# Other supersteps for sums and squares, another first side job, and the copies of the turned probabilities in another place

## The chip, the cores and the metric

The kernel runs on the 8 cores of one Trainium2 chip. Each core computes 4 of the 32 images by itself; nothing passes between cores. All arithmetic is float32. The time is that of the slowest core in device microseconds, the median of the runs shown. The engines are TensorE (PE, its weight loads shown as PEld), VectorE (DVE), ScalarE (ACT), GpSimd (POOL) and SyncE (SP, which issues most DMAs).

## What is computed

Two layers, each added to its input after a group normalisation over the whole image (32 groups of 6 channels). Layer 0 assigns each pixel to the most similar of four centres, in 8 heads and 4 folds of the image:

```python
val, xq = conv1x1(x, Wv, bv), conv1x1(x, W1, b1)          # 192 -> 256 channels; then split into heads and folds
centers = adaptive_pool(xq); center_values = adaptive_pool(val)
sim = sigmoid(beta + alpha * einsum('bmc,bnc->bmn', normed(centers), normed(xf)))
mask = one_hot(argmax(sim, axis=1)); sim = sim * mask
agg = (einsum('bmn,bnc->bmc', sim, vf) + center_values) / (mask.sum(-1, keepdims=True) + 1.0)
out = conv1x1(einsum('bmn,bmc->bnc', sim, agg), W2, b2)
```

Layer 1 is attention of each pixel over its 7 x 7 neighbours, in 6 heads of 32 channels:

```python
q, k, v = split(conv1x1(x, qkv_w, qkv_b)); q = q * scale; kp, vp = pad(k, 3), pad(v, 3)
attn = stack([einsum('bhdyx,bhdyx->bhyx', q, kp[.., dy:dy+H, dx:dx+W]) for (dy, dx) in 7 x 7])
attn = softmax(attn + bias_table, axis=2)
out = sum over (dy, dx) of attn * vp[.., dy:dy+H, dx:dx+W];  out = conv1x1(out, proj_w, proj_b)
x = x + conv0(group_norm(x));  x = x + conv1(group_norm(x))
```

## The kernel before

An image of 56 x 56 pixels and 192 channels lies in `xbuf` as 96 partitions x 2. Layer 1 works by windows of 8 x 8 queries against their 14 x 14 = 196 keys, in 7 bands of 7 windows. A unit is a window of a band with two heads; a *duo* is two units, and an image has 74 duos. The program is one list of *supersteps* g, the same on every engine, with two duos in each: SS = 37 an image, k = g % 37. "Step k" below means the superstep with that k. The attention of image n runs in g = 37n to 37n + 36; the layer 0 work of image n + 1 runs beside it as *side jobs*, and steps -37 to -1 are the prologue, where the first image's layer 0 runs alone. The last image (g from 111) has nothing of a next image beside it: this is the tail.

What happens in a step, by engine (line numbers of the profile):

- PE: `scores` of g (L1317), `attend` of g - 3 (L1294), `turn` of g - 2: the normalised probabilities of both duos transposed (L1331). Between the two turns stands the first side job of the step, `JOBS[g][0]`; the others follow the second turn. Both turns use the bank psT, so the second waits for the copy of the first. A turn can be a side job itself (`("turn", ...)`): then it has one of the three banks of the side jobs, psX, and waits only until the job three earlier is emptied.
- ACT: copy of the first turn (L657), exponentials of the first duo (L648), every few steps the copy of a finished band's attention into `ochan` (L667, L677), emptying of its first side job, the second turn's copy where `copier(g)` is "act", the exponentials of the second duo with its second side job between them, the rest of its side jobs, and squares of pieces of the next image's input (L683, two a piece).
- DVE: maxima of both duos (L826), urgent moments, the reciprocal of the sums `rden` (L1074) and, in steps where `divider` is "dve", the division by them (L1079), sums of the next image's input (L996), the first side job if it is its own, the second turn's copy (L834) where `copier(g)` is "dve", the other side jobs.
- POOL: the division (L612) in the other steps, in all of the last image, too. The pair of g - 1 is divided in step g and turned in step g + 1.

Side jobs: for layer 1 `qk` (queries and keys of a band, three parts; L1155), `v` (L1163), `proj` (L1169); for layer 0 `shift`, `mean`, `centres`, `spread`, `pixels`, `feat` (L1212), `tok` (transposes, L1218 and L1219), `sums`, `out0` and others. `plan` makes the lists JOBS, `emptier` names the engine that empties a job's bank. `ADDED` and `SQUARED` are the steps in which the quarters of the next image's input are summed (VectorE) and squared (ScalarE). `warm(n)` issues n transposes (L1129) with no use of the result.

## Time and profile before

| | us |
|---|---|
| median of 3 runs | 971.83 (969.62 to 972.47) |
| the profiled execution | 970.02 |
| its span, first to last instruction, on core 6, the slowest | 968.0 |
| spans of the other cores | 962.4 to 967.5 |
| TensorE busy | 897.9 (93%) |
| VectorE busy | 647.3 (67%) |
| ScalarE busy | 603.3 (62%) |
| GpSimd busy | 334.1 (35%) |

The times in the rows below are us from the start of the span, of core 6 unless another is named. A row of a timeline gives the start, the time to the end, the engine and line, what is written and read, and in brackets how long the engine had been idle before and what released it.

### The profile page before, as it was taken

What the parts mean: (1) busy time and instruction counts of PE and PEld (TensorE: products, weight loads), DVE (VectorE), ACT (ScalarE), POOL (GpSimd) and SP (SyncE); (2) the same over time, 40 slices, a digit from 0 to 9 for tenths busy, and PEclk for the clock granted to TensorE, in tenths of its full rate; (3) what the DMA queues carried; (4) which work ended last, traced back from release to release, by engine and by line L of the source; (5) the groups of instructions that cost most, each with busy time, mean ns of one, the idle gap of its engine ahead of it and who ended that gap; (6) DMA issues with size and microseconds to landing.
All of it is one profiled execution on the core that took longest, in us unless ns stands there. A gap on an engine that the chain in (4) does not pass through costs nothing.

```text
span 968.0 us, 28610 instructions; the slowest of 8 cores (962.4 to 968.0 us)
## 1 busy us (share of the span) xinstructions
PE 897.9 (93%) x10800; PEld 609.1 (63%) x10800; DVE 647.3 (67%) x2229; ACT 603.3 (62%) x1987; POOL 334.1 (35%) x244
## 2 busy tenths in 40 slices
PE   1898889999999999999999999999999999999997
PEld 1566556666665656676666665666667575766664
DVE  5475487655866787656776667956685667566674
ACT  4262387556567668556667668665665756666675
POOL 4131024277522022366633012337642202333343
PEclk8699999999999999999999999999999999999999
DMA  8104212120222222212214041212024031122241
GB/s 181 36 10 106 45 36 54 42 66 19 55 64 54 69 63 69 55 32 54 51 28 88 23 115 32 60 35 56 8 49 80 16 72 33 47 56 63 55 88 30
DMA packets 58863, 53.16 MB, mean 55 GB/s; under 512 B 10196, under 2 KB 55960, under 8 KB 58728
## 3 DMA queue, kind: packets, MB, share of 16 engines
q1 hardware_dynamic: 57380, 50.64, 22.8%
q8 instruction: 87, 1.43, 0.7%
q10 hardware_dynamic: 1348, 0.71, 0.4%
q14 instruction: 48, 0.39, 0.2%
HBM read 31.11 MB, written 20.28 MB: 53 GB/s over the span
## 4 chain that ended last, share of the span: by engine, by line
PE 75%; DVE 7%; ACT 7%; issue 5%; DMA 3%; POOL 1%; SPq 1%; ACTq 0%; DVEq 0%; POOLq 0%
PE bank L1331 13%; PE bank L1212 11%; PE bank L1155 10%; PE bank L1317 9%; PE bank L1169 8%; PE bank L1294 7%; PE bank L1163 6%; PE bank L1270 3%; ACT prob L648 3%; ACT probT L657 2%; ACT sq L683 2%; DMA xbuf<-in_x 2%; PE bank L1239 1%; DVE msc L826 1%; DVE probT L834 1%
## 5 line engine op out<-in xcount | busy, mean ns | idle before, releaser
L648 ACT ACTIVATE prob<-msc,nmx 128x196 f32<-128x196 f32 x588 | 263.4, 451 | 18.4 <-DVE nmx L826 10.2
L612 POOL TENSOR_TENSOR prob<-prob,rden 128x784 f32<-128x784 f32 x85 | 127.0, 1495 | 372.8 <-DVE rden L1074 372.8
L657 ACT ACTIVATE probT<-bank 112x512 f32<-112x512 f32 x208 | 123.8, 595 | 191.7 <-PE bank L1331 191.4
L826 DVE CUSTOM_DVE_ANT_0 msc<-bank,bmask 128x196 f32<-128x196 f32 x588 | 177.1, 356 | 63.4 <-PE bank L1317 61.6
L1331 PE MATMUL bank<-id_s,prob 128*112 128x128 f32 x1176 | 183.2, 280 | 13.5 <-ACT probT L657 12.5
L1331 PEld LDWEIGHTS bank<-id_s,prob 128*112 128x112 f32 x1176 | 125.8, 134 | 67.5 <-issue 52.4
L580 POOL TENSOR_TENSOR nrm<-nrm,nhalf 112x16 f32<-112x16 f32 x46 | 134.7, 2944 | 67.6 <-DVE nrm L1013 67.6
L1155 PE MATMUL bank<-xband,qk_s 96*128 96x448 f32 x336 | 139.7, 540 | 0.0
L1317 PE MATMUL bank<-kpad,qwin 32*64 32x196 f32 x2352 | 132.9, 336 | 2.0 <-DVE nmx L826 1.2
L1212 PE MATMUL bank<-wq,xtok 97*112 97x288 f32 x448 | 123.3, 415 | 3.4 <-ACT vst L711 1.7
L1294 PE MATMUL bank<-probT,vring 112*32 112x64 f32 (+1 forms) x4704 | 101.7, 223 | 13.3 <-DVE probT L834 8.9
L648 ACT ACTIVATION_READ_ACCUMULATOR prob<-msc,nmx 128x1 f32 x588 | 112.8, 192 | 0.0
L1317 PEld LDWEIGHTS bank<-kpad,qwin 32*64 32x64 f32 x2352 | 74.4, 129 | 60.2 <-issue 47.2
L1294 PEld LDWEIGHTS bank<-probT,vring 112*32 112x32 f32 (+1 forms) x4704 | 75.1, 109 | 58.5 <-issue 43.9
L1212 PEld LDWEIGHTS bank<-wq,xtok 97*112 97x112 f32 x448 | 78.1, 180 | 35.6 <-issue 7.9
L1169 PE MATMUL bank<-ochan,pt_s 128*128 128x448 f32 x224 | 93.6, 541 | 1.0 <-ACT ochan L677 1.0
L914 DVE SCALAR_TENSOR_TENSOR xbuf<-bank,cols,xbuf 96x448 f32<-96x448 f32 x56 | 38.1, 680 | 74.3 <-PE bank L1169 74.3
L1163 PE MATMUL bank<-vt_s,xband 97*112 97x192 f32 x448 | 85.1, 334 | 0.5 <-DVE xband L804 0.3
L834 DVE COPY probT<-bank 112x512 f32<-112x512 f32 (+1 forms) x88 | 59.2, 673 | 35.0 <-PE bank L1331 34.8
L722 ACT ACTIVATE sq<-bank 112x256 f32<-112x256 f32 x112 | 42.7, 382 | 62.8 <-PE bank L1212 61.7
L683 ACT ACTIVATE sq<-xbuf,nshift 96x784 f32<-96x784 f32 x64 | 60.5, 946 | 34.1 <-DVE nshift L934 22.4
L571 POOL TENSOR_SCALAR xtok<-xbuf,rstd,nmr 97x224 f32<-97x224 f32 (+1 forms) x84 | 49.5, 604 | 92.2 <-DVE xT L958 86.4
(139 smaller groups left out, 1069.3 us busy)
## 6 DMA issues: line engine op xcount, KB each, us to landing
vring<-value_map SPq DMA_DIRECT2D x256, 73.5 KB
value_map<-vst SPq DMA_DIRECT2D x56, 168.0 KB
out<-xbuf SPq DMA_DIRECT2D x56, 168.0 KB, 2.1
xbuf<-in_x SPq DMA_DIRECT2D x12, 672.0 KB, 5.9
xbuf<-in_x SPq DMA_DIRECT2D x4, 336.0 KB, 7.2
mask_scratch<-in_table SPq DMA_DIRECT2D x48, 1.5 KB
wq<-in_w1t ACTq DMA_DIRECT2D x2, 192.0 KB
mask_scratch<-bmask SPq DMA_DIRECT2D x1, 294.0 KB
```

Source lines behind the costliest of these rows:

```text
L580: nc.gpsimd.tensor_tensor(q, q, nhalf[0:TOK, 0:1].broadcast_to([TOK, 16]), ALU.pow).then_inc(s_root.sem, 1)
L612: nc.gpsimd.tensor_tensor(four, four, rden[:, k % 2, :, None].broadcast_to([128, 4, NK]), ALU.mult)\
L648: last = nc.scalar.activation(prob[:, n % PROBS, j, 0:NK], msc[:, n % SCORED, j, :], ACT.Exp, bias=nmx[:, n % SCORED, j:j + 1], scale=-1.0 ...
L657: nc.scalar.activation(probT[:, d % 2, 0:m], turned_bank(img, d)[0:KA, 0:m], ACT.Copy).then_inc(s_trs[d % 2].sem, 1)
L826: last = nc.vector.tensor_tensor_reduce(out=msc[:, n % SCORED, j, :], in0=psS[j][:, NK * (n % 2):NK * (n % 2) + NK], in1=bmask[:, pair, :] ...
L1155: last = mm(ps[:, 0:BAND], qk_s[:, t, 128 * k:128 * k + 128], xband[0:HC, (NBAND * img + b) % 2, t, :], start=(t == 0), stop=(t == 1))
L1163: last = mm(ps[0:TOK, o:o + C], xband[0:KP[t], (NBAND * img + b) % 2, t, q:q + TOK], vt_s[0:KP[t], t, :], start=(t == 0), stop=(t == 1))
L1169: last = mm(ps[:, 0:BAND], pt_s[:, e, HC * t:HC * t + 128], ochan[:, e, :], start=(e == 0), stop=(e == 1))
L1212: last = mm(ps[0:TOK, 0:D0 + HM], xtok[0:KP[t], c % 2, t, TOK * f:TOK * f + TOK], wq[0:KP[t], t, f // 2, HM * (f % 2):HM * (f % 2) + D0 + ...
L1294: last = mm(psO[0 if four else 1][q0:q0 + DH, 64 * c:64 * c + 64], vring[0:p, (STRIPS * img + ub + k) % VRING, c, v:v + DH], probT[0:p, d ...
L1317: last = mm(psS[j][64 * e:64 * e + 64, NK * (d % 2):NK * (d % 2) + NK], qwin[p0:p0 + DH, (NBAND * img + b) % 3, half, c, :], keys, start=T ...
L1331: one = mm_t(ps[0:KA, 256 * j + 128 * k:256 * j + 128 * k + 128], prob[:, (STEPS * img + d) % PROBS, j, KA * k:KA * k + KA], id_s[:, :])
```

## The change

It has these parts. (1) The sums of the four quarters of the next image's input go from steps 1, 2, 3, 6 to 0, 3, 4, 6; the squares, two together in steps 2, 3, 4 and 6 before, get a step each: 1, 1, 2, 3, 4, 4, 5, 6; the job `shift` goes from step 2 to 1. (2) The second turn stands alone, as first side job, also where the list begins with `shift` (step 1 of the second and third images); in steps 26 and 32 of an image and in nine steps of the last it did before. (3) Where a `tok` is first and the second job is none, the two are exchanged (steps 12, 15, 17, 20). (4) The first queries of the third band are emptied by VectorE in every image. (5) `copier` gives step 22 to ScalarE, too. (6) ScalarE copies the second turn before it empties its first side job. (7) In steps with a turn that stands alone VectorE copies the second turn right behind the maxima, before the moments, the reciprocal and the division. (8) The two halves of the last projection that need only the first part of `ochan` are issued before the wait for the second. (9) More warm transposes: 13 in place of 8 ahead of `spread`, 4 ahead of `pixels` and 4 ahead of the first `feat`, for the first image.

```diff
--- before.py
+++ after.py
@@ -84,7 +84,7 @@
 MEAN0, CENTRE, CHUNKS, SUMS, OUT, MEAN1, HEAD = 7, 8, 11, 26, 28, 32, 33
 COSINES, MINIMA, FIRSTS_OF, MASKS = (18, 23), (19, 24), (20, 25), (21, 25)
 
-ADDED, SQUARED = (1, 2, 3, MEAN0 - 1), (2, 3, 4, MEAN0 - 1)
+ADDED, SQUARED = (0, 3, 4, MEAN0 - 1), ((1, 1), (2, 3), (4, 4), (5, MEAN0 - 1))
 FEATS = SUMS - 5 - CHUNKS + 1
 
 BANDS = {2: (1, 4), 3: (5, 9), 4: (10, 14), 5: (15, 20), 6: (21, 25)}
@@ -164,7 +164,10 @@
         for n in range(max(len(own), len(middle))):
             mixed += middle[n:n + 1] + own[n:n + 1]
         jobs[g] = lead + mixed + end
-        if not jobs[g] or jobs[g][0][0] in ("mean", "sums"):
+        if g >= 0 and len(jobs[g]) > 1 and jobs[g][0][0] == "tok" and jobs[g][1][0] != "tok":
+
+            jobs[g][0:2] = jobs[g][1::-1]
+        if not jobs[g] or jobs[g][0][0] in ("mean", "sums", "shift"):
             jobs[g] = alone.get(g, []) + jobs[g]
     return jobs
 
@@ -179,7 +182,7 @@
 def emptier(job):
 
     by = BY[job[0]]
-    if job[0] == "qk" and job[3] == 0 and job[1] == B - 1 and job[2] > 1:
+    if job[0] == "qk" and job[3] == 0 and (job[1] == B - 1 and job[2] > 1 or job[2] == 2):
         return "dve"
 
     if job[0] == "tok" and job[1] == 0:
@@ -212,7 +215,7 @@
 
 def copier(g):
 
-    return "act" if g < SS * (B - 1) and CHUNKS <= g % SS < MEAN1 and g % SS != COSINES[1] - 1 else "dve"
+    return "act" if g < SS * (B - 1) and CHUNKS <= g % SS < MEAN1 else "dve"
 
 
 def for_scalar(g):
@@ -757,11 +760,11 @@
                             some = cosv[:, lo:hi, :].rearrange("p c n -> p (c n)")
                             nc.scalar.activation(some, some, ACT.Exp, bias=NBETA, scale=NA).then_inc(s_e.sem, 1)
 
-                for job in mine[0:1]:
-                    empty(job)
                 if copier(g) == "act":
                     for img, d in turned[1:2]:
                         copy_turned(img, d)
+                for job in mine[0:1]:
+                    empty(job)
                 for img, d in now[1:2]:
                     exponent(img, d, 0)
                 for job in mine[1:2]:
@@ -775,12 +778,13 @@
                     scale_query_bias()
                 if lay:
                     for n, at in enumerate(SQUARED):
-                        if k != at:
-                            continue
-                        if n == 0:
-                            act.wait_ge(s_emp["dve"].sem, EMPTIED["shift", own, 0])
-                        act.wait_ge(s_x[own % 2][n].sem, 16 * (own // 2 + 1))
-                        squares(own, 2 * n, [(0, n), (1, n)])
+                        for t in range(2):
+                            if k != at[t]:
+                                continue
+                            if n == 0 and t == 0:
+                                act.wait_ge(s_emp["dve"].sem, EMPTIED["shift", own, 0])
+                            act.wait_ge(s_x[own % 2][n].sem, 16 * (own // 2 + 1))
+                            squares(own, 2 * n + t, [(t, n)])
                     for n in range(4):
                         if k == OUT + n:
 
@@ -1062,6 +1066,16 @@
                     if d % 2 == 0:
                         dve.wait_ge(s_scores.sem, s_scores.at(img, d // 2 + 1))
                     maxima(img, d)
+                second = duos(g - TURN)[1:2] if copier(g) == "dve" else ()
+
+                def copy_second():
+                    for img, d in second:
+                        copy_turned(img, d)
+
+                by_itself = [job for job in JOBS[g] if job[0] == "turn"]
+                if by_itself:
+
+                    copy_second()
                 urgent = [job for job in JOBS[g] if job[0] == "mean" and job[2] == 1 or job[0] == "shift" and job[2] == 0]
                 for job in urgent:
                     empty(job)
@@ -1087,12 +1101,6 @@
                         dve.wait_ge(s_job.sem, INDEX[job] + 1)
                         chunk(job[2] + 2)
                 own = [job for job in JOBS[g] if emptier(job) == "dve" and job not in urgent]
-                second = duos(g - TURN)[1:2] if copier(g) == "dve" else ()
-
-                def copy_second():
-                    for img, d in second:
-                        copy_turned(img, d)
-
 
                 early = [job for job in own if job == JOBS[g][0]]
                 if early and early[0][0] == "qk" and early[0][3] == 2:
@@ -1100,7 +1108,8 @@
                 else:
                     for job in early:
                         empty(job)
-                    copy_second()
+                    if not by_itself:
+                        copy_second()
                 late = [job for job in own if job not in early]
                 for job in late[0:1]:
                     empty(job)
@@ -1164,9 +1173,19 @@
                                       start=(t == 0), stop=(t == 1))
                 elif kind == "proj":
                     b, t = job[2:]
+                    final = img == B - 1 and b == NBAND - 1
+                    if final and t == 0:
+
+                        other = "proj", img, b, 1
+                        pe.wait_ge(s_on.sem, s_on.at(img, 3 * b + 1))
+                        emptied(ORDERED[INDEX[other] - 3])
+                        for u, tile in ((0, ps), (1, psX[INDEX[other] % 3])):
+                            mm(tile[:, 0:BAND], pt_s[:, 0, HC * u:HC * u + 128], ochan[:, 0, :], start=True, stop=False,
+                               skip_group_check=True)
                     pe.wait_ge(s_on.sem, s_on.at(img, 3 * (b + 1)))
-                    for e in range(2):
-                        last = mm(ps[:, 0:BAND], pt_s[:, e, HC * t:HC * t + 128], ochan[:, e, :], start=(e == 0), stop=(e == 1))
+                    for e in range(1 if final else 0, 2):
+                        last = mm(ps[:, 0:BAND], pt_s[:, e, HC * t:HC * t + 128], ochan[:, e, :], start=(e == 0), stop=(e == 1),
+                                  skip_group_check=final)
                 elif kind == "mean":
                     pe.wait_ge(s_sum.sem, s_sum.at(img, job[2] + 1))
                     mm(ps[0:HC, 0:2], g_s[:, :], ssum[:, :], start=True, stop=True)
@@ -1193,11 +1212,13 @@
                         pe.wait_ge(s_csq.sem, 1)
                         warm(4)
                         pe.wait_ge(s_cn2.sem, 1)
-                        warm(8)
+                        warm(13)
                     pe.wait_ge(s_cunit.sem, s_cunit.at(img, 1))
                     for m in range(2):
                         last = mm_t(ps[:, 16 * m:16 * m + 16], cent[:, 128 * m:128 * m + 128], id_s[0:16, 0:16])
                 elif kind == "pixels":
+                    if img == 0:
+                        warm(4)
                     emptied(("spread", img))
                     for t in range(2):
                         for m in range(2):
@@ -1207,6 +1228,8 @@
                     c, f = job[2:]
                     pe.wait_ge(s_xtok.sem, s_xtok.at(img, c + 1))
                     if c == 0 and f == 0:
+                        if img == 0:
+                            warm(4)
                         emptied(("pixels", img))
                     for t in range(2):
                         last = mm(ps[0:TOK, 0:D0 + HM], xtok[0:KP[t], c % 2, t, TOK * f:TOK * f + TOK],
```

VectorE in the last image, where the second turn stands alone (L826, L830 after: maxima; `rden` is the reciprocal for POOL's division; `probT` the copied turn). Before:

```order
L826 ISA msc,nmx<-bank,bmask 128x196
L826 ISA nmx 128x1
L1074 RECIPROCAL rden<-den 128x4
L834 COPY probT<-bank 112x512
L826 ISA msc,nmx<-bank,bmask 128x196
```

The same place now:

```order
L830 ISA msc,nmx<-bank,bmask 128x196
L830 ISA nmx 128x1
L838 COPY probT<-bank 112x512
L1088 RECIPROCAL rden<-den 128x4
L830 ISA msc,nmx<-bank,bmask 128x196
```

The copy has moved ahead of the reciprocal.

ScalarE in steps 22 and 23 (`prob` are the exponentials of a unit, `ochan` the attention, `qwin` a side job's queries). Before:

```order
L648 ACTIVATE prob,den<-msc,nmx 128x196 x2
L667 ACTIVATE ochan<-bank 128x7x8x8
L702 ACTIVATE qwin<-bank,derived 128x448
L648 ACTIVATE prob,den<-msc,nmx 128x196 x2
L657 ACTIVATE probT<-bank 112x512
L648 ACTIVATE prob,den<-msc,nmx 128x196 x2
L677 ACTIVATE ochan<-bank 64x3x8x8
L677 ACTIVATE ochan<-bank 64x4x8x8
L696 ACTIVATE qwin<-bank,derived 64x4x64
L696 ACTIVATE qwin<-bank,derived 64x3x64
L657 ACTIVATE probT<-bank 112x512
```

And now:

```order
L651 ACTIVATE prob,den<-msc,nmx 128x196 x2
L670 ACTIVATE ochan<-bank 128x7x8x8
L660 ACTIVATE probT<-bank 112x512
L705 ACTIVATE qwin<-bank,derived 128x448
L651 ACTIVATE prob,den<-msc,nmx 128x196 x2
L660 ACTIVATE probT<-bank 112x512
L651 ACTIVATE prob,den<-msc,nmx 128x196 x2
L680 ACTIVATE ochan<-bank 64x3x8x8
L680 ACTIVATE ochan<-bank 64x4x8x8
L660 ACTIVATE probT<-bank 112x512
L699 ACTIVATE qwin<-bank,derived 64x4x64
L699 ACTIVATE qwin<-bank,derived 64x3x64
```

A copy has come to step 22, and the one of step 23 has moved ahead of the queries.

PE in step 17 (L1331 turns, L1218 and L1219 a `tok`, L1155 a `qk`). Before:

```order
L1331 MATMUL bank<-id_s,prob 112x128 x4
L1218 MATMUL bank<-id_s,xtok 112x97
L1219 MATMUL bank<-id_s,xtok 112x96
L1218 MATMUL bank<-id_s,xtok 112x97
L1219 MATMUL bank<-id_s,xtok 112x96
L1331 MATMUL bank<-id_s,prob 112x128 x4
L1155 MATMUL bank<-xband,qk_s 128x448 x2
```

And now:

```order
L1354 MATMUL bank<-id_s,prob 112x128 x4
L1164 MATMUL bank<-xband,qk_s 128x448 x2
L1354 MATMUL bank<-id_s,prob 112x128 x4
L1241 MATMUL bank<-id_s,xtok 112x97
L1242 MATMUL bank<-id_s,xtok 112x96
L1241 MATMUL bank<-id_s,xtok 112x97
L1242 MATMUL bank<-id_s,xtok 112x96
```

The `qk` and the `tok` have changed places around the second turn.

## Rows read from the trace of the kernel before

**Rows 1.** The page, part 1: busy time of each engine, share of the span, instructions.
```profile
PE 897.9 (93%) x10800; PEld 609.1 (63%) x10800; DVE 647.3 (67%) x2229; ACT 603.3 (62%) x1987; POOL 334.1 (35%) x244
```
**Rows 2.** Waits of PE by line and releaser: us in total, times, longest.
```profile
PE bank L1331 <- ACT probT L657: 12.5, 26, 1.1
...
PE bank L1294 <- DVE probT L834: 8.9, 12, 1.3
```
**Rows 3.** Prologue, PE's timeline: start, us, what, [idle before <-releaser].
```profile
26.85 2.79 PE L1129 MATMUL bank<-id_s 128*128 128x128 f32 x12 [1.19 <-DVE csq L1035]
...
34.77 7.14 PE L1212 MATMUL bank<-wq,xtok 97*112 97x288 f32 x16 [0.80 <-DVE wq L954]
...
56.59 4.15 PE L1212 MATMUL bank<-wq,xtok 97*112 97x288 f32 x16
```
**Rows 4.** Prologue of core 7, PE's timeline: the first 16 feature matmuls.
```profile
33.60 5.93 PE L1212 MATMUL bank<-wq,xtok 97*112 97x288 f32 x16 [0.80 <-DVE wq L954]
```
**Rows 5.** Table of windows: PE, PEld, DVE, ACT, POOL busy, granted clock, DMA.
```profile
38.00:39.00 1.00, 1.00 (x3) 0.66 (x3) 0.00 (x0) 0.05 (x1) 0.00 (x0) 0.50 0.03 2
```
**Rows 6.** Steps 2 to 5 of the second image, timelines of PE and ScalarE.
```profile
356.00 0.62 PE L1331 MATMUL bank<-id_s,prob 128*112 128x128 f32 x4 [0.69 <-ACT probT L657]
...
362.70 0.62 PE L1331 MATMUL bank<-id_s,prob 128*112 128x128 f32 x4 [1.08 <-ACT probT L657]
...
373.67 0.62 PE L1331 MATMUL bank<-id_s,prob 128*112 128x128 f32 x4 [0.29 <-ACT probT L657]
...
355.25 0.60 ACT L657 ACTIVATE probT<-bank 112x512 f32<-112x512 f32 x1 [1.79 <-PE bank L1331]
...
358.16 0.90 ACT L696 ACTIVATE qwin<-bank,derived 64x256 f32<-64x256 f32 x2 [0.81 <-PE bank L1155]
```
**Rows 7.** Steps 7 and 12 of the second image, PE and ScalarE.
```profile
384.17 0.62 PE L1331 MATMUL bank<-id_s,prob 128*112 128x128 f32 x4 [0.45 <-ACT probT L657]
...
413.18 0.62 PE L1331 MATMUL bank<-id_s,prob 128*112 128x128 f32 x4 [0.44 <-ACT probT L657]
...
415.34 0.64 ACT L702 ACTIVATE qwin<-bank,derived 128x448 f32<-128x448 f32 x1 [1.43 <-PE bank L1155]
```
**Rows 8.** Steps 23 and 24 of the second image, PE.
```profile
491.07 0.43 PE L1294 MATMUL bank<-probT,vring 112*32 112x64 f32 x16 [0.71 <-DVE probT L834]
...
495.81 0.43 PE L1294 MATMUL bank<-probT,vring 112*32 112x64 f32 x16 [0.59 <-ACT probT L657]
```
**Rows 9.** Steps 32 and 33 of the second image, PE and VectorE.
```profile
548.25 0.43 PE L1294 MATMUL bank<-probT,vring 112*32 112x64 f32 x16 [1.32 <-DVE probT L834]
...
549.37 2.76 PE L1163 MATMUL bank<-vt_s,xband 97*112 97x192 f32 x8
...
552.78 1.54 PE L1163 MATMUL bank<-vt_s,xband 97*112 97x192 f32 x8
...
545.77 0.16 DVE L918 TENSOR_TENSOR off<-bank,nshift 96x2 f32<-96x2 f32 x1 [0.63 <-PE bank L1174]
```
**Rows 10.** The last image, where the second turn stands alone: PE, VectorE, POOL.
```profile
921.65 1.09 PE L1331 MATMUL bank<-id_s,prob 128*112 128x128 f32 x8
...
924.13 1.08 PE L1331 MATMUL bank<-id_s,prob 128*112 128x128 f32 x8
...
929.73 0.72 PE L1294 MATMUL bank<-probT,vring 112*32 112x64 f32 x32 [1.25 <-DMA vring<-value_map]
930.38 1.09 PE L1331 MATMUL bank<-id_s,prob 128*112 128x128 f32 x8
...
922.33 0.17 DVE L1074 RECIPROCAL rden<-den 128x4 f32<-128x4 f32 x1
922.77 0.69 DVE L834 COPY probT<-bank 112x512 f32<-112x512 f32 x1 [0.27 <-PE bank L1331]
...
922.58 1.49 POOL L612 TENSOR_TENSOR prob<-prob,rden 128x784 f32<-128x784 f32 x1 [3.75 <-DVE rden L1074]
```
**Rows 11.** The end: PE's last eight matmuls.
```profile
961.60 3.25 PE L1169 MATMUL bank<-ochan,pt_s 128*128 128x448 f32 x8 [0.98 <-ACT ochan L677]
```

## The prediction

> **What bounds the kernel now.** I began with the page's engine line [rows 1]. TensorE (PE) is busy for 897.9 of 968.0 us, so only its idle time, 70 us, is for sale, and an engine beside it matters where PE waits for it. The waits of PE [rows 2] say who that is once the prologue is over: the copies of the turned probabilities, 12.5 us in 26 waits of the turns on ScalarE's copy and 8.9 in 12 waits of the attends on VectorE's. Both turns of a superstep (step, below) write one bank, psT, so the second waits until the first is copied out, unless the second is a side job with a bank of its own. Then I went to the timelines of the places that the diff touches, on the slowest core, and replayed each with the new order and the durations of its rows.
>
> **The change part by part.**
>
> *Prologue, -3.0.* The first 16 feature matmuls take 7.14 us, a later 16 take 4.15 [rows 3]: at 38 us the granted clock is 0.50, the level of 1.2 GHz [rows 5]. PE had paused 1.19 and 0.80 us in the 8 us before, and twice in between. The 13 further warm transposes cost 0.23 each at the low clock (2.79 by 12): the last four, 0.9, lie in the wait of 0.80, the other nine in the two waits between, so they delay little. If the clock is up when the features begin, 7.14 becomes 4.15. Bounds: 0, if it rises no sooner, and 3.0. Core 7's same 16 take 5.93 [rows 4], so there it is at most 1.8. I take 3.0 for core 6: a prologue that ends sooner is carried through by every later stage.
>
> The Trainium skill (TensorE: Matmul & The Clock Gate, Part 1: The HAM clock gate) says that how many slow matmuls come before the rise differs between runs of one kernel. The rows agree in kind (5.93 on one core, 7.14 on another), and by that rule this term could be anything between 0 and 3.0.
>
> *Steps 1 to 5, -0.65 for each of two images, -0.8 for one.* PE waits 0.69 and 1.08 for ScalarE's copy in steps 2 and 3 and 0.29 in step 5 [rows 6]. The copy of step 3 stands behind two squares of step 2; of the first three squares two now run in step 1, in ScalarE's idle time ahead of the copy at 355.25. Of its idle 1.79 and 0.81 there the replay leaves 0.55, and one square more (1.06) has run by then: the copy of step 3 comes 2.60 - 0.55 - 1.06, about 1.0, sooner, and PE gains 1.07. In step 4 the third band's first queries go to VectorE, but v then becomes ScalarE's first job, ahead of the second exponentials: its squares end some 0.45 later, the wait in step 5 grows from 0.29 to about 0.7, and 0.65 is left. VectorE's sums go from steps 1 and 2 to 0 and 4, past its copy of the second turn; by the replay VectorE is idle there ahead of that copy for longer than a pair of sums takes, so I cost them at nothing; without that cover a pair would cost PE up to its own length.
>
> *Steps 7 and 8, -0.3.* The wait of 0.45 at 384.17 [rows 7] goes, but what is late next is VectorE's chain to the pooled centres, for which PE then waits longer.
>
> *Swaps of the first side job (steps 12, 15, 17, 20), -1.0.* Each has a pause of 0.44 between the turns, as at 413.18 [rows 7], since the four transposes of a tok are too short to cover a copy; a qk or v of 1.5 us covers it. In step 12 the feature then needs the bank of that qk, which ScalarE empties (0.64) after its second copy; the replay has that end when the feature began before, so nothing is gained. In step 15 the projection waits likewise, for VectorE's emptying behind its division: nothing. In steps 17 and 20 nothing behind is late, and each pause goes, with its restart 0.5.
>
> *Steps 22 to 24, -1.5.* The attends wait 0.71 for VectorE's copy and 0.59 for ScalarE's [rows 8]. The first copy moves to ScalarE; the second now stands ahead of an emptying in two pieces. Both waits go, and the maxima of step 23 begin sooner.
>
> *Steps 32 and 33, -0.3.* The second turn of step 32 stands alone, before and now. The attend of step 33 waits 1.32 for VectorE's copy [rows 9]. The copy, ahead of the moments now, fills VectorE's idle 0.63, but the work behind it is without a gap up to the next band's normalisation, for which v waits. Gain: between 0, if v is late by all of it, and 0.63; by the replay 0.3.
>
> Per image 0.65 + 0.3 + 1.0 + 1.5 + 0.3 = 3.75, taken as 3.7; times the three images beside which a next one is worked on, -11.1. Ends: 0, if every wait returns as the next one, and the waits themselves, 0.69 + 1.08 + 0.45 + 4 x 0.44 + 0.71 + 0.59 + 1.32 = 6.6 an image, -19.8.
>
> *Tail, +6.9: the part that costs.* In nine steps of the last image (four, three, and two at the end) the second turn stands alone. The new order puts VectorE's copy of it ahead of the reciprocal. Queued behind the copy's wait for PE is that reciprocal; behind it waits POOL's division (1.49); and behind that PE's next turn. The rows [rows 10]: turn at 921.65, maxima end and reciprocal at 922.33, POOL 922.58 to 924.07, next turn 924.13, with the copy only at 922.77. Today's period is 2.44 to 2.48, with 0.06 to spare. The new one: 1.12 from turn to copy, 0.60 from a copy to the instruction behind it (its 0.69, less the overlap), 0.25 to POOL, 1.49, 0.05 = 3.51. The steps of the first group cost +1.03 and +1.07, then -0.30, as a DMA holds the attend anyway (1.25 at 929.73), and +1.07: +2.87. The second group adds 2.79 (three steps, the last of them cheaper, as PE waits for POOL there already) and the last two 1.28: +6.94 in all. Lower bound 0, if the copy is ready before the reciprocal could start; the 0.27 of idle ahead of it at 922.77 speaks against that.
>
> *End, -1.0.* Half of the last eight matmuls, 1.6 of their 3.25, need only the earlier copy and go into the wait of 0.98 for the last ones [rows 11]: the wait is the gain.
>
> **Sum.** -3.0 - 11.1 + 6.9 - 1.0 = -8.2. The profiled execution took 970.02, so 961.8; it lies 1.8 below the median of 971.83, so I predict 963.5.
>
> **The rivals.**
> - *Tail free.* The copy costs nothing, since PE finishes the pair of turns before VectorE ends the maxima: 956.5. Against it: the reciprocal began at 922.33, with the turns running until 922.74 [rows 10].
> - *The tail lowers the clock.* PE would pause about 1 us in each of nine steps. What a pause can do stands in step 33: after an idle of 1.32 eight matmuls of v take 2.76, later 1.54 [rows 9]. At the low level eight turns take 1.96 in place of 1.09, 0.9 more in each step; over four to eight steps 3.6 to 7.2, so 967 to 971. For it: that row. Against it: the pause of 1.25 at 929.73, after which eight turns still took 1.09 [rows 10].
>
> The Trainium skill (TensorE: Matmul & The Clock Gate, A second HAM failure mode: psum-queue depth-cycling) says that frequent short pauses of PE can make its clock swing up and down. By it the time would be that of this rival; the one pause of the tail before (1.25) bears it out no more than it denies it.
>
> - *The waits only move.* Each wait removed returns as the next one of the same step, as in steps 12 and 15 by my replay. Half of the images' gain goes: -11.1 becomes -5, 969.5.
> - *Slower: the new order on ScalarE.* In steps 11 to 31 the copy (0.60) goes ahead of the first emptying. If the emptying ends after PE comes to the third next job, PE waits. It decides where a copy (0.57 to 0.69) and an emptying (0.64) take longer than PE's two jobs in between. At a wait of 0.45, the price of the pauses [rows 7], in 11 steps of three images, it costs 15: 978. For it: step 12 above. Against it: most jobs there are of 1.5 us, longer than both together.
> - *The change does nothing.* Its orders could be the old ones where PE waits; the listings ahead of this show that they are not, and I leave it 0.01.
>
> **How the numbers follow.** Chances: forecast (960 to 967) 0.60; tail free 0.10; tail at the low clock 0.13; waits only move 0.08; slower 0.08; nothing 0.01. A measurement of this kernel tells 0.3% (2.9 us) from no change, so faster means below 968.9 and slower above 974.7. Faster: 0.60 + 0.10 + 0.04 of the low clock + 0.02 of the moved waits = 0.76; same: 0.09 + 0.06 + 0.01 = 0.16; slower 0.08. The range from 957 to 970 holds the forecast, most of the low clock and of the moved waits, and the upper part of the free tail; the bounds of the images' term alone (0 to -19.8) would reach from 955 to 975, and I take its middle two thirds.
>
> **What would show it.** In the changed kernel's trace: the first 16 feature matmuls near 4.2 us; no waits for ScalarE's copy of 0.7 to 1.1 in steps 2 and 3; no attend waiting in steps 23 and 24; in the tail, turns of four and four 3.5 us apart with PE waiting for POOL's probabilities (now none of that length), and nine of them; VectorE's last two results 0.8 to 1.0 sooner. Wrong would be: the tail's period still 2.5, the feature matmuls still at 7 us, or waits of side jobs on ScalarE's emptying in steps 11 to 31.

## The result, and the profile after

The changed kernel took 965.65 us (median), the kernel before 972.47 beside it; the ratio is 0.9899, 95% interval 0.9869 to 0.9929, so 1.0% faster. (In two of its five executions, 978.5 and 1008.95, the cores of one die ran at a lower clock; they are not in the ratio, and the median of the other three is 962.77.) The prediction was 963.5, range 957 to 970. The profiled execution took 965.65, the longest of those three. Its slowest core is again core 6, and its span went from 968.0 to 963.6: 4.4 us where the sum said 8.2. That is the low end of the gain: the mean span of the eight cores fell by 5.7, from 965.4 to 959.6, and the ratio amounts to 9.8.

The page's head and part 1:

```profile
span 963.6 us, 28648 instructions; the slowest of 8 cores (956.9 to 963.6 us)
...
PE 898.6 (93%) x10813; PEld 610.7 (63%) x10813; DVE 646.4 (67%) x2229; ACT 602.8 (63%) x1987; POOL 333.2 (35%) x244
```

PE's own work is what it was [rows 1], with 13 more instructions. The waits of PE have changed hands (us in total, times, longest):

```profile
PE bank L1354 <- POOL prob L615: 9.9, 10, 1.2
...
PE bank L1354 <- ACT probT L660: 4.4, 8, 0.9
...
PE bank L1235 <- ACT qwin L705: 1.6, 3, 0.5
...
PE bank L1317 <- DVE probT L838: 1.4, 4, 0.6
```

The turns' waits for ScalarE's copy went from 12.5 us to 4.4 and the attends' for VectorE's from 8.9 to 1.4 [rows 2]; of the 9.9 us of waits for POOL's division 9.6 are new, most of them in the tail.

Since PE starts its scores once in each step, the distance between two such rows is the length of a step, and the two kernels can be set against each other step by step. These differences agree on the eight cores within 0.05 us, but for what is named below the table (after minus before, us, median of the cores without a change of the clock; the steps left out moved by under 0.15):

| step | 1 | 2 | 3 | 4 | 5 | 7 | 8 | 12 | 17 | 20 | 23 | 24 | 33 |
|---|---|---|---|---|---|---|---|---|---|---|---|---|---|
| first image | +0.67 | +0.15 | -1.34 | -0.52 | +0.50 | -0.63 | +0.21 | +0.15 | -0.47 | -0.60 | -0.92 | -0.58 | -0.26 |
| second | +0.19 | -0.96 | -0.51 | 0 | +0.50 | -0.63 | +0.21 | +0.15 | -0.47 | -0.61 | -0.92 | -0.58 | -0.27 |
| third | +0.19 | -0.96 | -0.52 | 0 | +0.50 | -0.63 | +0.39 | +0.15 | -0.47 | -0.60 | -0.91 | -0.58 | -0.26 |

On some cores a fall of the granted clock comes or goes as well, by 1.3 to 2.2 us each: in step 33 of the second and third image it went from five and six cores, in the first image it came on core 6, and it went from step 4 there on two. Step 8 of the first image is +0.44 on core 6. Steps of the last image are longer: 27, 28, 30, 33 and 35 by 1.01 to 1.09, step 34 by 0.69; steps 8 and 29 moved by -0.8 to +0.6, differently on each core (in step 29 a DMA holds the attend). In the tail a step whose second turn stands alone now reads like this (timelines of PE, VectorE, POOL; start, us, what, [idle before]):

```profile
908.40 1.09 PE L1354 MATMUL bank<-id_s,prob 128*112 128x128 f32 x8
...
911.93 1.08 PE L1354 MATMUL bank<-id_s,prob 128*112 128x128 f32 x8 [1.02 <-POOL prob L615]
...
909.53 0.69 DVE L838 COPY probT<-bank 112x512 f32<-112x512 f32 x1 [0.36 <-PE bank L1354]
910.13 0.17 DVE L1088 RECIPROCAL rden<-den 128x4 f32<-128x4 f32 x1
...
910.38 1.49 POOL L615 TENSOR_TENSOR prob<-prob,rden 128x784 f32<-128x784 f32 x1 [4.80 <-DVE rden L1088]
```

Turn to copy 1.13, copy to reciprocal 0.60, to POOL 0.25, division 1.49, and PE turns again 3.53 us after the last time; before, it was 2.48 [rows 10].

The end (PE's timeline, then the table of windows with the granted clock as third number from the right):

```profile
952.30 0.87 PE L1354 MATMUL bank<-id_s,prob 128*112 128x128 f32 x6 [1.22 <-POOL prob L615]
...
954.63 3.36 PE L1183 MATMUL bank<-ochan,pt_s 128*128 128x448 f32 x4
957.78 2.74 PE L1187 MATMUL bank<-ochan,pt_s 128*128 128x448 f32 x4
```

```profile
950.00:952.00 2.00, 0.87 (x32) 0.54 (x32) 0.67 (x2) 0.49 (x2) 1.25 (x1) 1.00 0.00 0
...
954.00:956.00 2.00, 2.00 (x22) 1.30 (x15) 0.00 (x0) 0.70 (x2) 0.00 (x0) 0.50 0.00 0
```

The split of the last projection is there, and its wait of 0.98 is gone [rows 11], but the eight matmuls take 5.89 us from first to last in place of 3.25: behind a pause of 1.22 the granted clock is 0.50. And the prologue (PE's timeline):

```profile
27.64 3.86 PE L1138 MATMUL bank<-id_s 128*128 128x128 f32 x17 [1.19 <-DVE csq L1039]
...
34.64 4.14 PE L1235 MATMUL bank<-wq,xtok 97*112 97x288 f32 x16 [0.26 <-DVE wq L958]
...
101.56 0.30 PE L1191 MATMUL bank<-ssum,g_s 96*96 96x2 f32 x2 [0.96 <-DVE ssum L850]
102.47 0.34 PE L1193 MATMUL bank<-ssq,g_s 96*96 96x8 f32 x2 [0.60 <-ACT sq L686]
...
105.53 7.64 PE L1172 MATMUL bank<-vt_s,xband 97*112 97x192 f32 x32 [0.54 <-DVE xband L808]
```

The first 16 features take 4.14 in place of 7.14 [rows 3]. But later the 32 matmuls of the first values, `v`, take 7.64; in the kernel before they took 5.83 on this core, and 5.45 to 5.84 on all.

### The profile page after: what moved, and what is told of

Its sections match the earlier page's. It is cut to its first block, busy times and chain, and to the rows that moved or that the text cites. A ratio compares the mean times of both kernels' runs of the same rounds, so it can differ in the third digit from the quotient of the medians.

```text
span 963.6 us, 28648 instructions; the slowest of 8 cores (956.9 to 963.6 us)
## 1 busy us (share of the span) xinstructions
PE 898.6 (93%) x10813; PEld 610.7 (63%) x10813; DVE 646.4 (67%) x2229; ACT 602.8 (63%) x1987; POOL 333.2 (35%) x244
## 4 chain that ended last, share of the span: by engine, by line
PE 73%; DVE 10%; ACT 6%; issue 6%; POOL 3%; DMA 1%; SPq 0%; POOLq 0%; ACTq 0%; DVEq 0%
PE bank L1354 13%; PE bank L1235 10%; PE bank L1340 10%; PE bank L1164 9%; PE bank L1187 8%; PE bank L1317 7%; PE bank L1172 7%; PE bank L1293 3%; ACT sq L686 2%; ACT prob L651 2%; DVE msc L830 2%; DVE prob L1093 2%; POOL prob L615 1%; PE bank L1262 1%; DVE psums L1000 1%
## 5 line engine op out<-in xcount | busy, mean ns | idle before, releaser
L830 DVE CUSTOM_DVE_ANT_0 msc<-bank,bmask 128x196 f32<-128x196 f32 x588 | 177.0, 356 | 63.7 <-PE bank L1340 61.0
L1235 PE MATMUL bank<-wq,xtok 97*112 97x288 f32 x448 | 121.1, 409 | 3.5 <-ACT qwin L705 1.6
L1235 PEld LDWEIGHTS bank<-wq,xtok 97*112 97x112 f32 x448 | 75.8, 176 | 34.5 <-issue 6.9
L838 DVE COPY probT<-bank 112x512 f32<-112x512 f32 (+1 forms) x85 | 57.2, 673 | 37.4 <-PE bank L1354 37.1
```

The costliest lines, as they stand in the source:

```text
L830: last = nc.vector.tensor_tensor_reduce(out=msc[:, n % SCORED, j, :], in0=psS[j][:, NK * (n % 2):NK * (n % 2) + NK], in1=bmask[:, pair, :] ...
L1235: last = mm(ps[0:TOK, 0:D0 + HM], xtok[0:KP[t], c % 2, t, TOK * f:TOK * f + TOK], wq[0:KP[t], t, f // 2, HM * (f % 2):HM * (f % 2) + D0 + ...
```

## The experiments

Three questions were open: what the tail's new order and the clock at its end cost, what became of the prologue's gain, and which part of the change carries which step. In what follows csq is the moment when the first warm transposes shown above begin, behind PE's wait for VectorE's `csq` (27.64 there), and "csq to scores" the time from there to the first scores: it leaves out how late a core's first DMA lands. A fall of the clock in a step means that its matmuls ran at a granted clock of 0.50 for a while.

**tail_old: the old order in the tail alone.**

```diff
+                by_itself = by_itself and g < SS * (B - 1)
                 if by_itself:
                     copy_second()
```

> The changed kernel, but in the last image VectorE copies the second turn behind the reciprocal again, as before the change. Theory A (the copy ahead of the reciprocal delays POOL's division, and the 1.2 us pause that follows near the end is what lowers the granted clock for the last projection): steps 138 to 149 lose 1.0 us each again, seven steps together -5.6 in the step lengths, the last step pair -1.2, PE's last eight matmuls take 3.2 to 3.4 in place of the changed kernel's 5.9, so the span is 8 to 10 shorter than the changed kernel's: about 952 to 955 by span, 954 to 957 by time. Rival B (the low clock at the end comes from the split of the last projection): tail -5.6 to -6.9 only, last eight matmuls still near 5.9: 957 to 960 by time. Rival C (the tail's pauses were hidden by something else): the same time as the changed kernel, 962 to 966.

Measured: 953.35, ratio to the kernel before 0.9803 (0.9777 to 0.9829): some 9 us faster than the changed kernel by the two ratios, 10.4 by the mean span of the cores. Steps 27, 28, 30 and 33 to 35 of the last image are shorter by 1.04, 1.09, 1.01, 1.04, 0.69 and 1.01 again. From the last scores to PE's end it is 12.71 on every core, against 15.6 to 17.0 in the changed kernel. PE's end, on core 6:

```profile
940.80 1.77 PE L1184 MATMUL bank<-ochan,pt_s 128*128 128x448 f32 x4
942.41 1.67 PE L1188 MATMUL bank<-ochan,pt_s 128*128 128x448 f32 x4
```

Theory A holds for the order of the two instructions (the time is 0.65 below its range); the others fall. That the pause of 1.2 us is what lowers the clock, and not the pauses ahead of it as well, this run doesn't separate, as it takes out all of them. With the clock up, the split is worth what the prediction gave it: 12.71 against 13.73 in the kernel before.

**tail_only: the kernel before, with the tail's new order alone.**

```diff
+                by_itself = g >= SS * (B - 1) and [job for job in JOBS[g] if job[0] == "turn"]
+                if by_itself:
+                    copy_second()
                 urgent = ...
```

> The kernel before, with only this part of the change: in the last image's nine steps with a turn that stands alone VectorE copies the second turn ahead of the reciprocal. Theory A: +6.9 in the steps from the prediction, plus the last eight matmuls at the low clock (3.25 becomes 5.5 to 6.5): +9 to +10, 979 to 982 by time. Rival B (clock at the end is not due to it): +6.9 alone, 977 to 979. Rival C: no change, 970 to 973.

Measured: 981.61, ratio 1.0083 (1.0057 to 1.0109), so 0.8% slower: the same steps are longer by the same 1.04, 1.09, 1.02, 1.05, 0.69, 1.01, and the last eight matmuls take 4.6 to 5.5 on all cores. On core 6:

```profile
962.04 0.87 PE L1335 MATMUL bank<-id_s,prob 128*112 128x128 f32 x6 [1.23 <-POOL prob L612]
...
965.42 5.51 PE L1173 MATMUL bank<-ochan,pt_s 128*128 128x448 f32 x8 [0.98 <-ACT ochan L677]
```

So the order of two instructions on VectorE makes both costs by itself.

**no_split: the last projection not split.**

```diff
-                    for e in range(1 if final else 0, 2):
+                    for e in range(2):
```

> The changed kernel without the split of the last projection (both halves wait for the last copies again). Theory A: the low clock stays, since the pause ahead of the last turns stays; the last eight matmuls take 5.5 to 6.5, and the wait of about 1 us ahead of them is back: span +1.0. Rival B: the last eight run at 3.25: span 1.6 to 2 shorter than the changed kernel's.

(The two matmuls issued ahead of the wait are out as well.) Measured: one time of 964.98. The last eight take 4.65 to 6.31, so the split doesn't lower the clock. From the last scores to PE's end it is 16.4 to 19.0 (mean 17.2, changed kernel 16.8): less than the 1.0 expected. The wait of 0.98 is back, but how many of the eight run at the low clock differs from core to core in both kernels, so this one run doesn't size the rest.

**no_warm: without the added warm transposes.**

```diff
-                        warm(13)
+                        warm(8)
```

> The changed kernel without the 13 added warm transposes of the prologue. If they are worth what the trace of the changed kernel shows on seven cores (first 16 features 4.15 in place of 5.9 to 7.15, and 0.9 between the csq wait and the first feature): every core's first feature block takes 5.9 to 7.2, and csq to the layer 0 aggregation is 2.0 to 4.0 longer; by time +1 to +4. If the clock rises by chance alone: some cores still have 4.15, and the time is within 1 us.

(The two calls of `warm(4)` are out as well.) Measured: 964.48, ratio 0.992 (0.9891 to 0.9949): 1.7 us above the changed kernel's 962.77, but the two intervals overlap. The first expectation fits as far as it goes: the first feature block takes 6.2 to 7.1 on every core, csq to the first feature is 7.91 against 7.0, and csq to `v` is 2.5 longer in the mean of the cores. Of that 1.6 is left at the first scores (91.45 against 89.82), and on the slowest core of each run nothing (90.9 here, 90.8 there): `v` takes 5.45 or 5.8 on all eight cores here, 7.6 to 7.8 on three of the changed kernel, the slowest among them.

**mean_warm: tail_old, and the pauses ahead of that `v` filled, too.**

```diff
+                    early = img == 0 and job[2] == 1
+                    if early:
+                        warm(7)
                     pe.wait_ge(s_sum.sem, s_sum.at(img, job[2] + 1))
...
+                    if early:
+                        warm(4)
                     pe.wait_ge(s_sq.sem, s_sq.at(img, 2 * PIECES * (job[2] + 1)))
```

> The kernel tail_old (the changed one with the old order in the tail) with 7 and 4 more warm transposes of the prologue, ahead of the two waits of the second mean's side job (PE idle 0.96 and 0.60 there). In the changed kernel three of eight cores, and in tail_old three, run the 32 matmuls of the first values (v) after it at the low clock (7.6 to 7.8 us in place of 5.45), and the time from the csq wait to the first scores is 90.6 to 91.6 there against 88.1 to 88.8 elsewhere. Theory: the two pauses let the clock fall; filled, v takes 5.45 to 5.85 on all cores, csq to scores is at most 89 wherever the first features run at 4.15, and the time is 0 to 2 us below tail_old. Rival: the fall comes from where this stretch lies in time, not from the pauses: as many cores at 7.6 as before and no gain.

Measured: 952.74, ratio 0.9808 (0.9747 to 0.9869); `v` takes 5.45 on all eight cores, csq to scores is 88.1 to 89.5 (mean 88.65; tail_old 88.1 to 91.6, mean 90.07). Core 6, PE's timeline and a window:

```profile
98.88 0.93 PE L1139 MATMUL bank<-id_s 128*128 128x128 f32 x7
...
100.11 0.63 PE L1139 MATMUL bank<-id_s 128*128 128x128 f32 x4
...
103.97 5.45 PE L1173 MATMUL bank<-vt_s,xband 97*112 97x192 f32 x32 [1.36 <-DVE xband L808]
```

```profile
104.00:106.00 2.00, 2.00 (x13) 2.00 (x14) 0.67 (x2) 0.47 (x1) 0.00 (x0) 1.00 0.00 0
```

In the changed kernel the same window reads

```profile
104.00:106.00 2.00, 1.46 (x7) 1.08 (x6) 1.71 (x5) 0.00 (x0) 0.22 (x1) 0.50 0.00 0
```

Over all runs, `v` ran at 7.6 to 7.8 on 28 of 48 cores with the 13 added transposes alone, on 1 of 24 without them, on none of 40 with these 11 as well. Of the 48, the nine on which the first feature block stayed slow (6.3 to 6.6) all have `v` at 5.45: gain and loss mostly come together, and 11 of the 48 have the one without the other. The time differs too little from tail_old to say more than that it isn't slower.

**no_early: VectorE's early copy nowhere.**

```diff
+                by_itself = []
                 if by_itself:
```

> The changed kernel with VectorE's copy ahead of the moments and the reciprocal nowhere (steps 1 and 32 of the images either; the turns that stand alone stay). Theory: step 33 is longer by 0.26 on every core in all three images, and the fall of the clock behind its wait (v 2.76 in place of 1.54) returns on most cores in the second and third image: +1.7 each there, so 1 to 4 us over tail_old by span. Rival: the clock's fall there doesn't hang on the length of that wait: only +0.26 a step, and spells on one or two cores as in the changed kernel. In step 1 of the second and third image the moving back of the copy costs less than 0.3.

Measured: one time of 958.86. Step 33 is longer by 0.27 in the first and second image, and by 1.94 on all eight cores in the third, where the clock falls (PE, core 6):

```profile
766.32 0.43 PE L1318 MATMUL bank<-probT,vring 112*32 112x64 f32 x16 [1.32 <-DVE probT L838]
...
770.20 2.19 PE L1173 MATMUL bank<-vt_s,xband 97*112 97x192 f32 x8
```

In the changed kernel that one wait has become two, for the division and for the next band:

```profile
541.72 0.65 PE L1354 MATMUL bank<-id_s,prob 128*112 128x128 f32 x4 [0.83 <-DVE prob L1093]
542.85 1.53 PE L1172 MATMUL bank<-vt_s,xband 97*112 97x192 f32 x8 [0.47 <-DVE xband L808]
```

With the early copy the clock fell in step 33 in at most one of the 24 places (8 cores, 3 images) of any run; with the wait of 1.32 in 8 of 24 here, in 11 of 24 in the kernel before and in 16 of 24 in tail_only. The early copy makes the fall rarer, but the same 1.32 left the second image alone on all cores: its length doesn't decide alone. Not expected: step 4 of the first image is 0.52 longer on two cores and, with a fall of the clock, 2.2 on six; step 3 there has a turn that stands alone, too, and I hadn't counted its copy. In step 1 of the later images nothing moved.

**no_swaps: the first two side jobs not exchanged** (tail_old with the new condition in the plan switched off).

> tail_old without the exchange of the first two side jobs in steps 12, 15, 17 and 20. By the prediction: step 17 longer by 0.5, step 20 by 0.55 to 0.6, step 12 and 15 the same or shorter (0.15); 0.9 an image, so 2.8 us by span. Rival: steps 17 and 20 gained from the new order on ScalarE (the copy ahead of its first emptying), then the lengths of 17 and 20 stay as in tail_old.

Measured: step 17 +0.47, step 20 +0.60, step 12 -0.15, step 15 -0.11, in each image and on each core: 0.81 an image, where 0.9 was expected, as step 15 moves, too. One time, 957.25, of which 2.4 are these; csq to scores is 91.37 in the mean here (`v` slow on all eight cores), 1.3 above tail_old's.

**no_act: ScalarE's old order, and step 22's copy by VectorE.**

```diff
...
+                for job in mine[0:1]:
+                    empty(job)
                 if copier(g) == "act":
                     for img, d in turned[1:2]:
                         copy_turned(img, d)
-                for job in mine[0:1]:
-                    empty(job)
```

> tail_old with ScalarE's order as before (first side job emptied ahead of the second turn's copy) and VectorE copying in step 22. By the prediction: steps 23 and 24 longer by 0.9 and 0.6, 1.5 an image, 4.5 by span. Open: step 12, where the prediction has the copy delay the emptying for which a feature waits: it should be 0.2 to 0.5 shorter here; nothing elsewhere in steps 11 to 31. Rival (the slower case of the prediction): the new order delays emptyings in many of those steps, then many of them are shorter here.

(`copier` leaves out step 22 again, too.) Measured: one time of 955.04. Steps 23 and 24 +0.91 and +0.57; step 12 -0.76, more than expected; step 17 -0.14 in every image, and none of the others from 11 to 31 moved. So of the 1.48 that ScalarE's new order and its copy in step 22 give in two steps, 0.90 is lost in two others, and 0.58 an image is left. Step 12 with the new order, on PE in the changed kernel:

```profile
411.65 2.20 PE L1235 MATMUL bank<-wq,xtok 97*112 97x288 f32 x8 [0.52 <-ACT qwin L705]
```

and with the old:

```profile
408.91 2.12 PE L1236 MATMUL bank<-wq,xtok 97*112 97x288 f32 x8
```

**best: mean_warm, with the new order on ScalarE from step 22 on only.**

```diff
+                ahead = g % SS >= COSINES[1] - 1
+                if not ahead:
+                    for job in mine[0:1]:
+                        empty(job)
                 if copier(g) == "act": ...
...
```

> mean_warm with ScalarE's new order (the second turn's copy ahead of its first side job) only from step 22 on. From the run without that order: step 12 shorter by 0.76 in three images and step 17 of the third by 0.13, steps 23 and 24 keep their gain; prologue as in mean_warm. So 2.4 us less than mean_warm: 950.3 by time (949.3 to 951.5). Rival (step 12's 0.76 came from VectorE copying in step 22 or returns in step 13): as mean_warm, 952.7.

Measured: 950.22, ratio 0.9772 (0.9736 to 0.9808); in all three images step 12 is 0.76 shorter and step 17 0.13, and no other step moved on all cores alike.

**best_v: the same, and `v` of step 4 emptied behind the second duo's exponentials.**

```diff
+                held = mine if g >= 0 and g // SS < B - 1 and g % SS == 4 else []
+                if held:
+                    mine = []
...
-                for job in mine[2:]:
+                for job in mine[2:] + held:
```

> The kernel best, with ScalarE emptying the third band's first values (the v of step 4) behind the exponentials of the second duo. By the prediction's step 5: the changed kernel's longer wait there (0.79 in place of 0.29) comes from that v standing ahead of the exponentials. If so step 5 is shorter by 0.3 to 0.5 in three images, 1.2 us by time. Rival (the squares of step 4 alone make the copy late): ScalarE's work ahead of the copy is the same and step 5 keeps its length.

Measured: 949.35, ratio 0.9757 (0.9716 to 0.9797); step 5 is 0.88 shorter in every image, twice what was expected, as the whole wait goes. Step 5 of the second image in best,

```profile
364.77 0.62 PE L1365 MATMUL bank<-id_s,prob 128*112 128x128 f32 x4 [0.79 <-ACT probT L660]
```

and here:

```profile
361.41 0.62 PE L1368 MATMUL bank<-id_s,prob 128*112 128x128 f32 x4
```

By step lengths this is the fastest kernel, 2.66 below best; the times alone don't separate the two.

**no_steps: best, with steps 1 to 6 as before the change** (the old tables, `shift` in step 2 behind no turn of its own, the third band's first queries on ScalarE).

> The kernel best with the sums, squares, the shift and the third band's first queries of steps 1 to 6 as before the change. By the step lengths of the changed kernel against the one before: steps 1 to 8 longer by 0.95 in the first image (without the fall of the clock in step 4) and by 1.2 and 1.0 in the next two, so 3.2 us by span of scores; step 3 of the first image and step 2 of the others carry it, step 5 is 0.5 shorter. Rival: part of it came from other parts of the change, then less.

Measured: one time of 954.88. Step 3 of the first image +1.33, step 2 of the others +0.96, step 5 -0.44, step 1 -0.68 and -0.19, step 7 +0.69. Without the falls of the clock the three images are longer by 1.2, 1.7 and 1.1 here: the gain of steps 1 to 8 is this part's, and step 1 is its price.

**no_emptier: best, with the third band's first queries on ScalarE alone taken back.**

> The kernel best with the third band's first queries emptied by ScalarE again (one part of the change alone taken back). If that part is what makes step 5 longer by 0.5, step 5 is 0.4 to 0.5 shorter here and step 4 at most as much longer: no difference over the image, or a gain of up to 0.5. If it is what makes step 3 to 4 shorter (0.5), the image is longer by up to 0.5. Open; the prediction has it as +0.42 beside a gain that it didn't separate.

Measured: one time of 950.70. Step 5 is 0.44 shorter in every image; step 4 doesn't move; step 8 is +0.36 in the second image and -0.32 in the third. So this part of the change costs 0.1 to 0.8 an image in best; whether it still does where `v` is emptied later, as in best_v, was not run.

## Why the prediction was right, and where it was wrong

By its own terms, on core 6:

| term | predicted | measured |
|---|---|---|
| prologue, csq to scores | -3.0 | -1.84 |
| three images | -11.1 | -12.0 |
| tail, up to the last scores | +5.7 | +5.5 |
| the last turns and the end | +1.28 - 0.98 = +0.3 | +3.3 |

A start 0.8 later makes the rest of the 4.4: PE waits 11.4 for the DMA of its identity matrix at the start, 10.5 before.

That the time came out near the forecast is partly luck. The end cost 3.0 us more than the sum had and the prologue gave 1.2 less, while the images gave 2.2 more in the mean of the cores, by falls of the clock that went. The sum had nothing for these, though [rows 9] show one.

*The images: right in most steps.* Steps 22 to 24 gave 1.49 of 1.5, the swaps 1.07 of 1.0 in steps 17 and 20, while steps 12 and 15, put at nothing, cost 0.15 and 0.11, step 33 0.27 of 0.3, steps 7 and 8 0.2 to 0.4 of 0.3, steps 1 to 5 0.5 and 0.8 of 0.8 and 0.65; 10.9 together without the falls of the clock. That step 12 gains nothing was right, and no_act shows the reason given to be the right one: ScalarE's copy ahead of the emptying, 0.76. The lengthening of step 5 was right in kind, and best_v shows its cause, the `v`; the trace has 0.50 where I had 0.42. Missed in steps 1 to 5: step 1 itself, +0.67 and +0.19, which no_steps puts to this part, and the early copy of step 3 in the first image, -0.52 in step 4. In the first image the two nearly cancel, by chance. There half of step 1's price is a term that the sum had at nothing, VectorE's sums in step 0. Its emptying of the keys now stands behind them, and PE waits for it (timelines of VectorE and PE, core 6):

```profile
120.67 1.84 DVE L1000 TENSOR_REDUCE psums<-xbuf 96x4 f32<-96x784 f32 x2
...
123.99 3.27 PE L1164 MATMUL bank<-xband,qk_s 96*128 96x448 f32 x8 [0.34 <-DVE kpad L913]
```

The rival "slower by the order on ScalarE" was true in two steps, 12 by 0.76 and 17 by 0.14, not in eleven.

*The tail: right.* A period of 3.53 against 3.51; tail_old and tail_only show it from both sides. Up to the last scores the price of putting the copy first is 5.5 us on core 6, of 5.7, and the rival of a free tail falls.

*The end: wrong.* The step that failed is "the wait is the gain", -1.0: the split does give 1.0, as tail_old shows, but its eight matmuls ran at the low level of the clock, which the prediction had in a rival for the tail's nine steps and priced at 0.9 in each of four to eight. Behind the tail's seven pauses of about 1.0 the clock stayed up (1.08 for eight turns after 1.02). It fell near the end of the one of 1.22 ahead of the last turns or up to 1.3 us behind it, on all cores. That the new order brings this fall is shown by tail_old and tail_only; whether the 1.22 would do so without the seven pauses ahead of it is not. Together some 3 us: mechanism in the list, place and price wrong. The rule of the Trainium skill that was weighed there (TensorE: Matmul & The Clock Gate, A second HAM failure mode: psum-queue depth-cycling), a clock that swings under frequent short pauses, did not show in the tail's seven steps with pauses of 1.0, where the measurement decides; at the end the clock fell, but once and behind a longer pause.

*The prologue: mis-sized.* "If the clock is up when the features begin, 7.14 becomes 4.15" held on seven of eight cores and 0.9 came on top ahead of them, but "a prologue that ends sooner is carried through by every later stage" did not: the clock fell at the next pauses, and `v` lost 1.8. It measured -1.84 on this core and -1.8 in the mean of eight, and by time less than the executions scatter (no_warm). mean_warm shows that the loss goes where those pauses are filled; no_warm, with the same pauses unfilled and `v` at 5.45 or 5.8, shows that they don't bring it by themselves. The Trainium skill says that the number of slow matmuls differs between runs of one kernel (TensorE: Matmul & The Clock Gate, Part 1: The HAM clock gate). The cores of this run agree with it in kind: the first block took 4.15 on seven and 6.51 on the eighth.

Open: why the same pauses bring the low clock on some cores and not on others, and in one image but not in another. The runs show what fills or splits a pause to help, not what decides.

## What to carry to other kernels

Replaying the new order by hand, with durations from the rows and each engine's queue in program order, gave the gains and losses that it looked at to some 0.1 us a step; it is worth the time, but only as far as the clock stays where it is, and it missed 0.11 to 0.67 in steps where an instruction was taken to cost nothing. Before an instruction is moved ahead of another, ask what waits behind that other one: here a copy that nobody was late for went ahead of a reciprocal that stands at the head of another engine's 1.5 us, and taking just that back turned 1.0% into 2.0%. A stretch that was sped up by filling its pauses has to be followed to the next pauses, since the clock can be lost again there.

## What the runs showed of the hardware that was not expected

The granted clock fell behind pauses of 0.96 and 0.60 (`v` 7.64) on some cores, yet stayed up behind one of 1.36 (`v` 5.45) when the pauses ahead of it were filled. On core 6 of no_warm it stayed up, with `v` at 5.45, behind 0.96, 0.60 and 1.36 unfilled. Behind pauses of 1.02 that came every 3.5 us it stayed at 1.00 in the tail; behind the one of 1.22 that followed it was 0.50 on every core.
